# First batch in plain rows and turned by TensorE, layer 0's matrices in column blocks, and ScalarE taking the statistics of two late outputs

## The diff under test

Ahead of the first slot, batch 0 is loaded in plain rows, by the transfer that loads it as the residual; TensorE transposes it in six pieces into three PSUM banks, and ScalarE and VectorE split it from there. `W_right[0]` and `W_left[0]` arrive and are split in blocks of 128 output columns, on two queues. The first projection runs its three passes one behind the other instead of interleaved; the warming transposes are 16 and, behind the six, 3 more. Tiles of batch 1 are issued ahead of the adjacency, and the bias of layer 1 is loaded later. VectorE turns the next batch ahead of the first adjacency. In the last slot ScalarE takes sum and squares of the outputs of the last two batches but one (`accum_out`), VectorE does no `bn_stats` for them and takes over the low parts of `hl` from GpSimd; the output statistics are kept per stream instead of per half, and the orders of the last slot and of the ending on the three engines are changed. The counts of semaphores follow.

```diff
     HL = H + 2
-    WARM_UP = 62
+    WARM_UP = 16
+    WARM_MORE = 3
...
+        def w_block(w, n, c):
+
+            at = slice(c * P, (c + 1) * P)
+            return w_stage[:, n, :, at], w[0].rearrange("(k p) h -> p k h", p=P)[:, :, at]
...
                 start = Slot(0, 0)
-                fill_x(start, range(QUARTERS // 2))
-                load_w(0, 0, w_right)
+                load_residual(start)
+                for c in range(NH):
+                    sp.dma_start(*w_block(w_left, 1, c)).then_inc(block_loaded[1][c], 16)
                 load_w(0, 2, w_lin)
+                fill_x(start.shift(1))
                 load_adj(start)
-                fill_x(start.shift(1))
-                for l in range(L):
-                    sp.dma_start(b_row[:, l, :], b_lin[l].partition_broadcast(P)).then_inc(bias_loaded, 16)
+                sp.dma_start(b_row[:, 0, :], b_lin[0].partition_broadcast(P)).then_inc(bias_loaded, 16)
                 load_adj(start.shift(1))
...
+                    steps = [(k, a, b) for k in range(NH) for a, b in PASSES]
+                    if is_first(s) and c == 0:
+                        steps = [(k, a, b) for a, b in PASSES for k in range(NH)]
+                    for step, (k, a, b) in enumerate(steps):
+                        if is_first(s) and c == 0 and side == 0 and a == "hi":
+                            pe.wait_ge(ht_hi_ready if b == "hi" else ht_lo_ready, k + 1)
+                        if is_first(s) and a == "lo":
+                            pe.wait_ge(w_lo_ready, 2 * c + side + 1)
+                        last = nc.tensor.matmul(proj[c][:, at:at + S], w[a][:, s.layer, k, c * P:(c + 1) * P],
+                                                ht[b][:, s.half, k, :],
+                                                start=(step == 0), stop=(step == len(steps) - 1))
...
+                pe.wait_ge(x_res_loaded[0], 16)
+                for k in range(NH):
+                    for i in range(NS):
+                        last = nc.tensor.transpose(first_bank[k][:, i * P:(i + 1) * P],
+                                                   x_res[:, 0, i, k * P:(k + 1) * P], ident[:, :])
+                    last.then_inc(first_turned, 1)
+                for _ in range(WARM_MORE):
+                    nc.tensor.transpose(spare[:, 0:P], ident[:, :], ident[:, :])
...
+            def take_first(k):
+                act.wait_ge(first_turned, k + 1)
+                nc.scalar.copy(ht["hi"][:, 0, k, :], first_bank[k]).then_inc(ht_hi_ready, 1)
+
+            def take_block(n, c):
+                at = slice(c * P, (c + 1) * P)
+                act.wait_ge(block_loaded[n][c], 16)
+                nc.scalar.copy((wr, wl)[n]["hi"][:, 0, :, at], w_stage[:, n, :, at]).then_inc(w_hi_ready, 1)
...
+            def sum_block(s, i):
+
+                at = s.stream, slice(i, i + 1)
+                n = (s.phase - LAST.phase + 2) * NS + i + 1
+                yi = zy[:, s.stream, i, :]
+                act.wait_ge(resid_ready, s.done_layer(NS, i + 1))
+                act.wait_ge(squares_ready, n - 1)
+                nc.scalar.activation(unused[:, :], yi, ACT.Identity,
+                                     accum_out=out_sum[:, at[0], at[1]]).then_inc(out_sum_ready, 1)
+                act.wait_ge(out_sum_ready, n)
+                nc.scalar.activation(minus_mean[:, at[0], at[1]], out_sum[:, at[0], at[1]], ACT.Identity,
+                                     scale=-1.0 / H).then_inc(minus_mean_ready, 1)
+                act.wait_ge(minus_mean_ready, n)
+                nc.scalar.activation(unused[:, :], yi, ACT.Square, bias=minus_mean[:, at[0], at[1]],
+                                     accum_out=squares[:, at[0], at[1]]).then_inc(squares_ready, 1)
+
+            def last_slot(s):
+                prev, before = s.shift(-1), s.shift(-2)
+                exponent(prev, 1)
+                take_g(s, 0)
+                rectify(before)
+                take_g(s, 1)
+                sum_block(before, 0)
+                take_g(s, 2)
+                scale(prev)
+                take_hl(s, 0)
+                take_hl(s, 1)
+                sum_block(before, 1)
+                exponent(s, 0)
...
             def first():
-                for quarter in range(QUARTERS // 2, QUARTERS):
-                    act.dma_start(*load_tiles(x, 0, tiles[:, 0], quarter)).then_inc(tiles_loaded[0], 16)
-                act.dma_start(w_stage[:, 1], w_left[0].rearrange("(k p) h -> p k h", p=P)).then_inc(w_loaded[0][1], 16)
+                act.dma_start(*w_block(w_right, 0, 0)).then_inc(block_loaded[0][0], 16)
                 act.wait_ge(consts_ready, 1)
                 nc.scalar.copy(warm[:, :], ident[:, 0:1])
-                take_h(Slot(0, 0))
-                for n in range(2):
-                    take_w(0, n)
+                for c in range(1, NH):
+                    act.dma_start(*w_block(w_right, 0, c)).then_inc(block_loaded[0][c], 16)
+                take_block(0, 0)
+                for k in range(NH):
+                    take_first(k)
+                take_block(1, 0)
+                for c in range(1, NH):
+                    for n in range(2):
+                        take_block(n, c)
 
             def last():
                 exponent(LAST, 1)
+                for i in range(NS):
+                    sum_block(LAST.shift(-1), i)
+                finish(LAST.shift(-2))
                 finish(LAST.shift(-1))
...
+            def split_hl_late(s, i):
+                dve.wait_ge(hl_hi_ready, s.done(NS, i + 1))
+                nc.vector.tensor_tensor(hl["lo"][:, i, 0:H], hl_full[:, i, :], hl["hi"][:, i, 0:H].bitcast(F32),
+                                        ALU.subtract).then_inc(hl_lo_ready, 1)
...
+            def last_slot(s):
+                prev = s.shift(-1)
+                mask_scores(prev, 1)
+                weigh(prev)
+                split_g(s, 0)
+                split_g(s, 1)
+                measure_context(prev)
+                centre(prev)
+                norm_scalars(prev)
+                split_g(s, 2)
+                add_bias(s, 0)
+                add_bias(s, 1)
+                add_residual_late(prev)
+                mask_scores(s, 0)
+                split_hl_late(s, 0)
+                split_hl_late(s, 1)
...
                 if is_first(s):
                     split_lin(0, range(NH))
-                    transpose_adj(s)
                 if exists(nxt):
                     transpose_h(nxt)
+                if is_first(s):
+                    transpose_adj(s)
...
-                if is_last(s):
-                    add_residual_late(prev)
                 mask_scores(s, 0)
-                if is_last(s):
-                    measure(prev)
 
             def first():
                 for j in range(NS):
                     nc.vector.memset(hl["hi"][:, j, H:HL].bitcast(F32), 1.0).then_inc(ones_ready, 1)
-                transpose_h(Slot(0, 0))
-                split_first(Slot(0, 0))
-                for n in range(2):
-                    split_w(0, n)
+                split_w_block(0, 0)
+                for k in range(NH):
+                    split_first(k)
+                split_w_block(1, 0)
+                for c in range(1, NH):
+                    for n in range(2):
+                        split_w_block(n, c)
 
             def last():
-                before = LAST.shift(-1)
+                prev, before = LAST.shift(-1), LAST.shift(-2)
+                weigh_block(LAST, 0)
                 mask_scores(LAST, 1)
-                weigh_block(LAST, 0)
-                split_block(LAST, 0)
+                split_p_block(LAST, 0)
                 weigh_block(LAST, 1)
-                split_block(LAST, 1)
-                out_variance(before)
+                split_p_block(LAST, 1)
+                out_variance_summed(before)
                 measure_context(LAST)
                 centre(LAST)
+                out_scalars(before)
                 norm_scalars(LAST)
+                out_variance_summed(prev)
                 scale_last(LAST)
-                out_scalars(before)
+                out_scalars(prev)
                 add_residual_late(LAST)
                 measure(LAST)
...
             def last():
+                out_deviation(LAST.shift(-2))
+                deviation(LAST)
                 out_deviation(LAST.shift(-1))
-                deviation(LAST)
```

More of the change, by code:

```diff
@@ L135, in build @@
         shift = sb("shift", [P, NS])
[L136 to L140, removed]
+        out_stats = sb("out_stats", [P, STREAMS, NS, 6])
+        out_moments = sb("out_moments", [P, STREAMS, NS, 2])
+        out_var = sb("out_var", [P, STREAMS, NS])
+        out_inv = sb("out_inv", [P, STREAMS, NS])
+        out_shift = sb("out_shift", [P, STREAMS, NS])
+        out_sum = sb("out_sum", [P, STREAMS, NS])
+        minus_mean = sb("minus_mean", [P, STREAMS, NS])
+        squares = sb("squares", [P, STREAMS, NS])
+        unused = sb("unused", [P, H])
```

(87 more changed lines are left out.)

## What the kernel has to compute

```python
# x: (32, 256, 384), adj: (32, 256, 256) of 0 and 1, L = 2 layers, H = 384
h = x
for l in range(L):
    m_left = einsum('bsh,oh->bso', h, W_left[l])
    m_right = einsum('bsh,oh->bso', h, W_right[l])
    u_left = einsum('bih,bjh->bij', h, m_left) / sqrt(H)
    u_right = einsum('bih,bjh->bij', h, m_right) / sqrt(H)
    u = u_left * triu(adj, 0) + u_right * swapaxes(triu(adj, 1), 1, 2)
    e = exp(u) * adj
    attention = e / (sum(e, axis=2) + 1e-10)
    h_lin = einsum('bsh,oh->bso', h, W_lin[l]) + b_lin[l]
    ctx = attention @ h_lin
    h = relu(layer_norm(ctx, ln_a[l], ln_b[l]))     # ddof=1, eps=1e-3
out = layernorm(x + h)                              # eps=1e-5
```

## Baseline

| | before |
|---|---|
| time, median of 3 runs | 980.55 us (979.78 to 983.06) |
| the profiled execution's own time | 977.38 us |
| span of the profile | 975.6 us |
| TensorE matmul busy | 961.3 us (99% of the span) |
| VectorE busy | 770.0 us (79%) |
| ScalarE busy | 517.2 us (53%) |
| GpSimd busy | 384.5 us (39%) |
| chain that ended last, TensorE's share | 96% |
| DMA, 0 to 25 us | 5.46 MB, mean 218 GB/s |

### Profiler output for the unedited kernel

The page is one execution under the profiler, slowest core; times in us unless marked ns, Lnnn a source line. Parts: engine busy times, 40 slices in busy tenths (PEclk is TensorE's granted clock), DMA queues, the critical chain, the costliest instruction groups (busy, mean ns, idle before and its releaser), DMA issues.

```text
span 975.6 us, 18827 instructions
## 1 busy us (share of the span) xinstructions
PE 961.3 (99%) x6626; PEld 959.6 (98%) x6626; DVE 770.0 (79%) x1696; ACT 517.2 (53%) x1069; POOL 384.5 (39%) x424
## 2 busy tenths in 40 slices
PE   9999999999999999999999999999999999999994
PEld 8999999999999999999999999999999999999994
DVE  4877898768977788777887688877888777986777
ACT  4555555456545455455554555554655555555552
POOL 1222563234641356323553235521545315642243
PEclk9999999999999999999999999999999999999998
DMA  8833245332442334513354224532246232462101
GB/s 214 174 94 70 54 109 127 67 71 65 109 121 49 71 72 103 136 49 55 90 105 115 60 45 103 130 77 66 40 107 149 70 63 50 103 149 66 34 17 49
DMA packets 306990, 85.26 MB, mean 87 GB/s; under 512 B 271312, under 2 KB 306896, under 8 KB 306896
## 3 DMA queue, kind: packets, MB, share of 16 engines
q1 hardware_dynamic: 304784, 83.07, 37.9%
q10 hardware_dynamic: 2112, 0.98, 0.4%
HBM read 58.85 MB, written 25.17 MB: 86 GB/s over the span
## 4 chain that ended last, share of the span: by engine, by line
PE 96%; DVE 1%; DMA 1%; issue 1%; ACT 0%; POOL 0%; SPq 0%; POOLq 0%; ACTq 0%; DVEq 0%
PE proj L389 42%; PE proj L400 20%; PE score L411 20%; PE ctx_ps L426 14%; DMA w_stage<-in_L_gnn_W_right 1%; POOL zy L865 0%; DVE zy L753 0%; SPq L264 0%; DVE wt_lo L616 0%; PE spare L363 0%; DVE stats L691 0%; DVE masked L659 0%; DVE out_stats L723 0%; DVE h_t L621 0%; POOLq L82 0%
## 5 line engine op out<-in xcount | busy, mean ns | idle before, releaser
L508 ACT CAST g_hi<-proj 128x512 fp32r<-128x512 f32 x192 | 112.8, 588 | 183.8 <-PE proj L389 183.8
L846 POOL TENSOR_TENSOR hl_lo<-hl_full,hl_hi 128x384 fp32r<-128x384 f32 x128 | 144.3, 1139 | 101.3 <-ACT hl_hi L513 101.3
L389 PE MATMUL proj<-ht_hi,wr_hi 128*128 128x256 f32 x576 | 162.1, 281 | 0.0
L389 PE MATMUL proj<-ht_hi,wr_lo 128*128 128x256 f32 x576 | 161.9, 281 | 0.1
L389 PE MATMUL proj<-ht_hi,wl_lo 128*128 128x256 f32 x576 | 161.9, 281 | 0.0
L389 PE MATMUL proj<-ht_lo,wl_hi 128*128 128x256 f32 x576 | 161.8, 281 | 0.0
L389 PE MATMUL proj<-ht_lo,wr_hi 128*128 128x256 f32 x576 | 161.5, 280 | 0.0
L389 PE MATMUL proj<-ht_hi,wl_hi 128*128 128x256 f32 x576 | 161.4, 280 | 0.0
L644 DVE TENSOR_TENSOR g_lo<-proj,g_hi 128x512 fp32r<-128x512 f32 x192 | 129.7, 675 | 18.0 <-ACT g_hi L508 17.0
L400 PE MATMUL proj<-wt_hi,ht_hi 128*128 128x384 f32 x384 | 130.9, 341 | 0.0
L400 PE MATMUL proj<-wt_lo,ht_hi 128*128 128x384 f32 x384 | 129.9, 338 | 0.0
(11 more groups left out here) (86 smaller groups left out, 2325.4 us busy)
## 6 DMA issues: line engine op xcount, KB each, us to landing
x_res<-in_x SPq DMA_DIRECT2D x32, 384.0 KB, 3.9
z_rows<-zy SPq DMA_DIRECT2D x32, 384.0 KB, 2.5
tiles<-z_rows SPq DMA_DIRECT2D x128, 96.0 KB, 3.0
tiles<-in_x SPq DMA_DIRECT2D x126, 96.0 KB, 3.2
out<-zy SPq DMA_DIRECT2D x31, 384.0 KB, 2.7
adj_tiles<-in_adj SPq DMA_DIRECT2D x128, 64.0 KB, 2.7
adj_stage<-in_adj SPq DMA_DIRECT2D x32, 256.0 KB, 3.1
w_stage<-in_L_gnn_W_right SPq DMA_DIRECT2D x2, 576.0 KB, 6.4
```

Source lines behind the costliest of these rows:

```text
L389: last = nc.tensor.matmul(proj[c][:, at:at + S], w[a][:, s.layer, k, c * P:(c + 1) * P], ht[b][:, s.half, k, :], start=(k == 0 and a == b) ...
L508: nc.scalar.copy(g["hi"][:, c, :], proj[c][:, :]).then_inc(g_hi_ready, 1)
L846: nc.gpsimd.tensor_tensor(hl["lo"][:, i, 0:H], hl_full[:, i, :], hl["hi"][:, i, 0:H].bitcast(F32), ALU.subtract).then_inc(hl_lo_ready, 1)
```

## Expected

The prediction took TensorE to bound the kernel, busy without a gap from its first product to its last scores. Start and tail sum to 4.2 - 0.3 + 1.2 - 0.3 = 4.8 us, from 980.55 to 975.7 us, range 973.4 to 979.6.

## On the chip

The edit hardly moved the run time (-0.23%).

| | before | after |
|---|---|---|
| time, median of 20 runs each, alternated | 982.1 us (979.78 to 986.08) | 979.63 us (977.36 to 982.27) |
| ratio of after to before | | 0.9977, 95% interval 0.9967 to 0.9986 |
| the profiled execution's own time | 977.38 us | 977.40 us |
| span of the profile | 975.6 us | 975.7 us |

The change makes the kernel 0.23% faster, 2.3 to 2.5 us where 4.8 were forecast. The two traces differ by 0.1 us only: the profiled execution of the kernel before was quicker than every one of its 20 timed runs, that of the kernel after is among the quickest of its own. So the traces tell where time moved, and the runs by how much the median did; the 2.3 to 2.5 us of the medians can't be read off this pair of traces.

What follows compares the result with a forecast made beforehand.

Steps and rivals of the forecast that it cites:

- the lead of 4.2 us at the first product: Start of the kernel: the first product runs at about 6.1 us instead of 10.3, a gain of 4.2 us.
- The roundings of later blocks follow: Start: roundings of later weight blocks fit within the 2.1 us that TensorE spends on each block.
- the way to the other side: First slots: adjacency and second batch land late, TensorE waits some 5 us and cools; 981.5 us, unchanged to slower.
- The adjacency, which it named too: First slots: adjacency lands late because the queues carry the same load of small packets; part of the 981.5 us case.
- The start's own term: Before the first product: batch there at about 4.8 us, transposes and roundings 1.3 more; 4.2 us gained, less 0.3.
- cost no extra: Start: the six transposes run ahead of the first product and add no time.
- an allowance of 0.3: Start: 0.3 us allowed for work at TensorE's slow rate, with sixteen warming transposes lasting until about 4.8 us.
- The ending's term: Behind the last scores: second masking comes near 959.6 us instead of 960.72, the chain gains some 1.2 us, less 0.3.
- gives back 0.3: Ending: small operations added behind the masking chain cost 0.3 us of its gain.
- the two terms: Start and ending: 4.2 less 0.3 us before the first product, 1.2 less 0.3 us behind the last scores.

## Review

### Why the prediction was wrong

**What was measured.** The forecast was 975.7 us, 4.8 us below 980.55, range 973.4 to 979.6. The kernel took 979.63 us against 982.1 in alternated runs, 2.3 to 2.5 us less: the direction held, the size was half. In the two traces, both of quick executions, the time is even: slot 2 begins 1.7 us later and the ending is 1.6 us shorter. Where the medians gained their 2.4 us stays open.

**The main cause: the lead won at the start is lost in slot 1, to a transfer whose time had not moved.** Batch 2's tiles are turned by VectorE in slot 1. SyncE issues them behind three matrices of layer 1 and the small loads of its rows, at 23.59 us before and 23.41 after, and they are there for VectorE at 31.19 and 31.35. Before, TensorE began slot 1 at 25.55, VectorE stood 0.80 us for the tiles, and TensorE did not pause. After, slot 1 begins at 21.47 and VectorE stands 5.04 us for them. Everything that VectorE does in that slot comes behind them in its order, so TensorE pauses 0.91 and 2.88 us. After that it runs its 18 score products in 4.79 us instead of 3.13, most of them at a granted clock of 0.51: 1.7 us more. Slot 1 lasts 21.01 us instead of 15.22, the lead of 4.08 turns into a lag of 1.71. With that one transfer issued 4.8 us earlier, ahead of the matrices, slot 1 lasted 15.13 us, slot 2 began 4.9 us sooner, and the kernel took 973.05 us. The other 1.7 of these 6.6 us is not placed; the same move gave the kernel before 2.4 us in the medians (980.37 against 982.81), though slot 2 began no sooner in its trace.

The Trainium skill, "TensorE: Matmul & The Clock Gate", Part 1, says that the clock gate's default is half rate and that activity releases it. The trace agrees with the release: the granted clock reads 0.51 from 38.1 to 41.3 us and 1.00 from 42 us on, with TensorE busy all the while. The fall is less regular. The clock still read 1.00 for the first 0.4 us behind the pause of 2.88 us, and with the new start but the old ending, pauses of 1.50 and 2.89 us left it at 1.00.

**The step that failed: the lead of 4.2 us at the first product was carried unchanged into the sum ("The roundings of later blocks follow", "That is 4.2 us").** The first slots' inputs were checked as far as block roundings of slot 0, not whether batch 2's tiles were ready for a slot 1 that comes 4 us sooner. The kernel before showed it: VectorE stood 0.80 us for these tiles at 31.19, so the transfer was already the last to arrive, and no part of the diff issued it sooner. The prediction named this as the way to the other side ("the queues carry the same load", "second batch land late", "TensorE waits some 5 us in the first slots, and cools") and gave it 981.5 us; it was right in kind, off by one batch, and had too small a chance (0.04 for slower, 0.18 for within 0.3%). It also blamed the load of the queues. The load alone was not the cause: with the same transfers in another order TensorE had no pause there. The adjacency, which it named too, cost TensorE 0.2 us in slot 0 of the changed kernel's trace and 1.5 us in that of the kernel with the tiles moved.

**The start's own term was met in part by luck.** The first product was expected at 6.1 us and came at 7.10, 3.2 us sooner than before and not 4.2. The batch landed at 5.27 rather than 4.8. The six transposes, said to "cost no extra", and the three warming ones behind them stand ahead of the first product in TensorE's order and took 1.83 us, the six at 0.22 us each, half rate; 1.3 us and an allowance of 0.3 were too light. But the kernel before did not run unhindered from its first product: its first column block took 3.19 us, the next one 2.11, and in the changed kernel the first took 2.37. So slot 1 was reached 4.08 us earlier all the same, against 4.2 less 0.3.

**The ending's term was too small.** 1.2 less 0.3 us were expected; in the traces the stretch from the last score to the end fell from 17.0 to 15.4 us, 1.6. The context product follows the scores 1.86 us sooner (2.39 us behind them instead of 4.25), where 1.2 was expected; what comes behind it gives back 0.3, as expected. With the new start but the old ending the stretch took 17.0 us again. The runs fit this but do not measure it: that kernel took 981.32 us, 1.7 above the full change by the medians and 0.9 by the ratios.

**What the two terms are worth with the transfer moved.** Against the kernel before with the same move, the trace reaches slot 2 3.23 us sooner (37.60 for 40.83), and its ending is the one of 15.4 us. 3.2 and the ending's 1.6 make 4.8 us, the size of the forecast. The two spans differ by more, 6.6 us (970.8 to 977.4), and the medians by 7.3 (973.05 to 980.37): that trace of the kernel before also lost 1.1 us between slot 2 and the last score and 0.6 us in its ending, to a slow clock. So both terms are real, but that they add up to the forecast does not make it right.

### What to carry to other kernels

When a stage is made to start earlier, list the next inputs of the following two stages with the time each lands, and compare those with the new time of need; an input for which an engine already stands a little, like 0.8 us here, is the new limit. Issue transfers on a queue in the order of need: three matrices of layer 1, first read at 31.56 us, stood ahead of the tiles that VectorE was waiting for from 26.3 us on, and putting them behind was worth 6.6 us, more than the whole change. A pause of TensorE can cost more than its own length, but not each time: 3.8 us of waiting brought 1.7 us of slow clock in the changed kernel, and 4.4 us of waiting brought none with the new start and the old ending.

### What the runs showed that was not expected

Two traces lose time inside the loop, which may be part of the spread of the runs. In the trace with the new start alone, five times TensorE's first product of a slot waits 0.3 us for `ht_lo`, and the stretch from slot 2 to the last score is 2.9 us longer; in that of the kernel before with early tiles there are two such waits and 1.1 us more, so each costs about 0.6 us. The three traces that take 917.8 us for this stretch have none. VectorE's rows at two of the five and at a slot without one (start us, us):

```profile
350.83 0.96 DVE L832 SCALAR_TENSOR_TENSOR out_shift<-out_moments,out_inv 128x2 f32<-128x2 f32 x1
351.72 1.70 DVE L705 TENSOR_TENSOR ht_lo<-h_t,ht_hi 128x768 fp32r<-128x768 f32 x1
...
366.21 0.96 DVE L832 SCALAR_TENSOR_TENSOR out_shift<-out_moments,out_inv 128x2 f32<-128x2 f32 x1
367.10 1.70 DVE L705 TENSOR_TENSOR ht_lo<-h_t,ht_hi 128x768 fp32r<-128x768 f32 x1
...
381.92 0.14 DVE L832 SCALAR_TENSOR_TENSOR out_shift<-out_moments,out_inv 128x2 f32<-128x2 f32 x1
381.98 0.94 DVE L705 TENSOR_TENSOR ht_lo<-h_t,ht_hi 128x768 fp32r<-128x768 f32 x1
```

The same subtraction takes 1.70 or 0.94 us. GpSimd is at `hl_lo`, from 350.76 to 352.60, when the first begins. The tiny operation ahead of it takes 0.96 us beside GpSimd too, and 0.14 at the slot without a wait. In the third case its `hl_lo` begins at 382.16, behind VectorE's 381.98. The Trainium skill, "SBUF — State Buffer", section "SBUF: two separate sides", says that VectorE, in an operation with two SBUF inputs, and GpSimd take a shared port pair as an exclusive lock, and whoever starts first keeps it for the whole instruction; these rows agree. Why some executions have five such waits and some none was not tried, nor why the 4 runs of the changed kernel with early tiles lie within 0.7 us of each other, and those of the others within 3.5 to 7.

SyncE needs very different times to issue the same thing: in the kernel after, four transfers of 96 KB in tiles took 6.78 us from 3.85 us on, 5.01 us from 23.41 on and 2.67 us from 31.86 on. The DMA engines' share in these stretches was 1.17, 1.14 and 0.86; what makes the issuing slow was not tried. The issues of one queue follow each other without a gap from 0.78 to 27.27 us, so their order is an order in time for the issuing too.
